# Bilinear field interaction on one core: all jobs on one half of the batch and then the other, with more product buffers

**Trace summary.** The page is one execution under the profiler, slowest core; times in us unless marked ns, Lnnn a source line. Parts: engine busy times, 40 slices in busy tenths (PEclk is TensorE's granted clock), DMA queues, the critical chain, the costliest instruction groups (busy, mean ns, idle before and its releaser), DMA issues.

```text
span 584.4 us, 21350 instructions
## 1 busy us (share of the span) xinstructions
PE 571.9 (98%) x10144; PEld 179.1 (31%) x10144; DVE 562.9 (96%) x496; ACT 12.1 (2%) x19; POOL 510.9 (87%) x123
## 2 busy tenths in 40 slices
PE   7999999999999999999999999999999999999996
PEld 3233323333323332332222332322233223332332
DVE  3999999999999999998999999899999999999995
ACT  0000000000000000000000000000000000000000
POOL 2867999699699969997899889689988998799975
PEclk9999999999999999999999999999999999999999
DMA  8999701000500001005400001530010402440011
GB/s 295 399 408 343 274 29 34 20 18 13 194 22 12 21 17 56 11 20 174 177 19 16 21 11 56 191 132 11 20 52 13 163 20 56 151 150 2 2 38 38
DMA packets 23510, 54.06 MB, mean 93 GB/s; under 512 B 2304, under 2 KB 11008, under 8 KB 23424
## 3 DMA queue, kind: packets, MB, share of 16 engines
q1 hardware_dynamic: 20832, 47.98, 23.3%
q10 hardware_dynamic: 2592, 4.72, 2.2%
HBM read 47.97 MB, written 4.72 MB: 90 GB/s over the span
## 4 chain that ended last, share of the span: by engine, by line
PE 74%; DVE 17%; DMA 4%; POOL 2%; POOLq 1%; ACT 1%; SPq 1%; issue 0%; ACTq 0%; DVEq 0%
PE tps L251 57%; DVE prod L352 17%; PE rps L305 16%; DMA mult<-x_multipliers 4%; POOL prod L237 2%; PE tps L259 1%; POOLq L97 1%; ACT sums L210 1%; SPq L164 0%; ACTq L212 0%; SPq L163 0%; SPq L144 0%; SPq L140 0%; DVEq L350 0%
## 5 line engine op out<-in xcount | busy, mean ns | idle before, releaser
L237 POOL TENSOR_TENSOR prod<-prod 128x2048 f32<-128x2048 f32 x112 | 510.0, 4609 | 65.6 <-DVE prod L352 65.6
L352 DVE TENSOR_TENSOR prod<-tps,mult 128x1024 f32<-128x1024 f32 x464 | 526.3, 1225 | 14.2 <-PE tps L251 8.3
L251 PE MATMUL tps<-xs,weights 64*32 64x512 f32 x7680 | 463.3, 592 | 5.4 <-DVE prod L352 3.3
L251 PEld LDWEIGHTS tps<-xs,weights 64*32 64x32 f32 x7680 | 128.1, 106 | 313.8 <-DVE prod L352 218.7
L305 PE MATMUL rps<-prod,ones_quad 64*32 64x512 f32 x1792 | 119.8, 589 | 1.1 <-POOL prod L237 1.0
L305 PEld LDWEIGHTS rps<-prod,ones_quad 64*32 64x32 f32 x1792 | 35.0, 107 | 63.0 <-issue 59.1
L352 DVE TENSOR_TENSOR prod<-tps,xs 128x1024 f32<-128x1024 f32 x32 | 37.4, 1227 | 0.0
L305 PE MATMUL rps<-prod,ones_pair 64*32 64x512 f32 x384 | 25.4, 589 | 0.0
L210 ACT ACTIVATE sums<-rps 128x512 f32<-128x512 f32 x18 | 10.8, 600 | 569.1 <-PE rps L305 565.3
L259 PE MATMUL tps<-xs,weights 64*32 64x512 f32 x256 | 15.4, 589 | 0.0
L305 PEld LDWEIGHTS rps<-prod,ones_pair 64*32 64x32 f32 x384 | 7.6, 107 | 13.0 <-issue 13.0
(11 more groups left out here) (1 smaller groups left out, 0.1 us busy)
## 6 DMA issues: line engine op xcount, KB each, us to landing
mult<-x_multipliers SPq DMA_DIRECT2D x21, 1024.0 KB, 8.2
xs<-x_t SPq DMA_DIRECT2D x31, 512.0 KB, 13.7
weights<-w_t SPq DMA_DIRECT2D x56, 128.0 KB, 2.7
sums_t<-sums ACTq DMA_DIRECT2D x18, 256.0 KB, 2.0
mult<-x_multipliers SPq DMA_DIRECT2D x4, 256.0 KB, 5.1
weights<-w_t SPq DMA_DIRECT2D x12, 64.0 KB, 1.8
xs<-x_t SPq DMA_DIRECT2D x2, 256.0 KB, 4.4
```

The lines of the kernel that those rows point to most:

```text
L237: nc.gpsimd.tensor_tensor(into, into, other, ALU.add).then_inc(added, 1)
L251: last = nc.tensor.matmul(tps[32 * q:32 * q + 32, buf, row, :], weights[E * row:E * row + E, slot, at:at + 32], x_part(row, k, b, c), star ...
L352: nc.vector.tensor_tensor(into, tps[:, i % TBUF], multiplier(job, h, b, c), ALU.mult).then_inc(prod_ready, 1)
```

**Timings so far.**

| what | before |
|---|---|
| time, median of 3 | 586.16 us (585.68 to 586.76) |
| the profiled execution: its time, its span | 586.17 us, 584.4 us |
| PE busy, share of span | 571.9 us, 98% |
| DVE busy | 562.9 us, 96% |
| POOL busy | 510.9 us, 87% |
| ACT busy | 12.1 us, 2% |
| DMA, read from HBM | 47.97 MB |
| granted TensorE clock | 0.999 |

**Reference program.**

```python
# x: (2048, 32, 64) float32, kernel: (64, 496, 64) float32
row, col = np.triu_indices(32, k=1)          # 496 pairs of fields
p, q = x[:, row], x[:, col]
out = jnp.einsum('bni,oni,bno->bn', p, kernel, q)
```

**Modification.** The outer order is turned round: all 68 jobs on the first half of the batch, then all on the second, with the quads of a group in falling order of the mover there. `xs` holds all 16 x tiles for one half of the batch, and the second half is loaded over the first when its last reader is done. Multipliers have three slots of half the batch. Weights are loaded once for each half, so twice in all. `prod0` has nine buffers instead of four, `prod1` five instead of three, and the sums come six halves late, fewer near the end. The loads are put in order by when their place is free and when they are needed, at most eight halves ahead (`LEAD`). The sixteen small matmuls ahead of the first job are gone. The last group's second row is copied by VectorE and stored by SyncE. The dictionaries for adds by DMA and products by GpSimd are empty, so neither is done.

```diff
-XSLOTS = XT - 2
-H0BUF = 4
-H1BUF = 3
+P0BUF = 9
+P1BUF = 5
 WBUF = 8
+MBUF = 3
-SUM_LAG = 3
+SUM_LAG = 6
+LEAD = 8
-WARM = 16
...
+DIAG = [(12, 13, 14, 15), (8, 9, 10, 11), (4, 5, 6, 7), (0, 1, 2, 3)]
+PLAIN = [("pair", 7), ("diag", 0), ("pair", 6), ("diag", 1), ("pair", 5), ("pair", 4), ("diag", 2), ("pair", 3),
+         ("pair", 2), ("diag", 3), ("pair", 1), ("pair", 0)]
+def jobs_in_order(b):
+    quads = [("quad", g, k) for g in range(FIELDS // 4 - 1, 0, -1)
+             for k in (range(2 * g) if b == 0 else range(2 * g - 1, -1, -1))]
+    spread = len(PLAIN) if b == 0 else len(PLAIN) - 1
+    out = []
+    for n, job in enumerate(quads, 1):
+        out.append(job)
+        out += [PLAIN[i] for i in range(len(PLAIN)) if min((i + 1) * len(quads) // spread, len(quads)) == n]
+    return out
-HALVES = [(n, b) for n in range(NJ) for b in range(2)]
+HALVES = [(job, b) for b in range(2) for job in jobs_in_order(b)]
+DMA_ADDS = {}
+GPSIMD_MULTIPLIES = {}
...
+def loads_in_order():
+    out = []
+    for m in range(1, NH):
+        out.append((m - WBUF, m, ("weights", m)))
+    for k in range(XT):
+        for b in range(2):
+            if (k, b) == (0, 0):
+                continue
+            users = halves_with_mover(k, b) + ([half_with_pair_multiplier(k, b)] if k % 2 else [])
+            free = -1
+            if b:
+                free = max(halves_with_mover(k, 0) + ([half_with_pair_multiplier(k, 0)] if k % 2 else []))
+            out.append((max(free, min(users) - LEAD), min(users), ("x", k, b)))
+    for i in range(1, len(MULTIPLIERS)):
+        free = halves_with_multiplier(i - MBUF)[-1] if i >= MBUF else -1
+        need = halves_with_multiplier(i)[0]
+        out.append((max(free, need - LEAD), need, ("multiplier", i)))
+    return [what for _, _, what in sorted(out)]
+def lag_of(m):
+    return min(SUM_LAG, max(1, (NH - 1 - m) // 2 + 1))
...
-        xs = sb("xs", [128, XSLOTS, BATCH])
-        mult = sb("mult", [128, 2, 2, BATCH])
+        xs = sb("xs", [128, XT, HB])
+        mult = sb("mult", [128, MBUF, 2, HB])
...
-            load_x(0, 1)
-            load_multiplier(0, 1)
-            load_weights(1)
-            load_x(1, 0)
-            load_x(1, 1)
...
+            for what in loads_in_order():
+                if what[0] == "weights":
+                    load_weights(what[1])
+                elif what[0] == "x":
+                    load_x(what[1], what[2])
+                else:
+                    load_multiplier(what[1])
+            sp.wait_ge(sums_copied[1], GROUPS_OF_SUMS)
+            sp.dma_start(out[GROUPS_OF_SUMS - 1, 1], sums[:, 1, :]).then_inc(sums_stored[1], 16)
...
-            for _ in range(WARM):
-                nc.tensor.matmul(rps[0:32, 1, 0:62], ones_quad[:, 0:32], ones_quad[:, :], start=True, stop=True)
...
+            dve.wait_ge(half_summed, NH)
+            dve.wait_ge(sums_stored[1], 16 * (GROUPS_OF_SUMS - 1))
+            nc.vector.tensor_copy(sums[:, 1, :], rps[:, 1, :]).then_inc(sums_copied[1], 1)
```

More of the change, by code:

```diff
@@ L13 @@
 XT = FIELDS // 2
-XSLOTS = XT - 2
-GROUPS = FIELDS // 4
 TBUF = 3
-H0BUF = 4
-H1BUF = 3
+P0BUF = 9
+P1BUF = 5
 WBUF = 8
+MBUF = 3
 PLACES = 16
-SUM_LAG = 3
+SUM_LAG = 6
+LEAD = 8
 SCRATCH = 4096
-WARM = 16
[L30 to L41, removed]
+DIAG = [(12, 13, 14, 15), (8, 9, 10, 11), (4, 5, 6, 7), (0, 1, 2, 3)]
@@ L42 @@
+HALVES = [(job, b) for b in range(2) for job in jobs_in_order(b)]
+NH = len(HALVES)
+JOBS = jobs_in_order(0)
 NJ = len(JOBS)
-HALVES = [(n, b) for n in range(NJ) for b in range(2)]
-GROUPS_OF_SUMS = -(-len(HALVES) // PLACES)
+GROUPS_OF_SUMS = -(-NH // PLACES)
 QUAD_CHUNKS = [(0, 0), (0, 1), (1, 0), (1, 1)]
 PLAIN_CHUNKS = [(0, 0), (0, 1)]
-MULTIPLIERS = [("quad", 7, 0), ("diag", 0, 1), ("quad", 6, 1), ("diag", 1, 0), ("quad", 5, 1), ("diag", 2, 0),
-               ("quad", 4, 1), ("quad", 3, 0), ("diag", 3, 1), ("quad", 2, 1), ("quad", 1, 0)]
@@ L55, in chunks_of @@
-def chunks_of(job):
-    return QUAD_CHUNKS if job[0] == "quad" else PLAIN_CHUNKS
+def chunks_of(m):
+    return QUAD_CHUNKS if HALVES[m][0][0] == "quad" else PLAIN_CHUNKS
+CHUNKS = [(m, h, c) for m in range(NH) for h, c in chunks_of(m)]
+QUADS = [m for m in range(NH) if HALVES[m][0][0] == "quad"]
 def chunks_before(m):
-    return sum(len(chunks_of(JOBS[n])) for n, _ in HALVES[:m])
+    return sum(len(chunks_of(p)) for p in range(m))
 def quads_before(m):
-    return sum(JOBS[n][0] == "quad" for n, _ in HALVES[:m])
@@ L67, in x_slot, with by_gpsimd, gpsimd_before, dve_before @@
-def x_slot(k):
-    return k if k < XSLOTS else k - 2
+    return sum(q < m for q in QUADS)
+DMA_ADDS = {}
+GPSIMD_MULTIPLIES = {}
+def by_gpsimd(m, h, c):
+    return (h, c) == (0, 0) and m in GPSIMD_MULTIPLIES
+def gpsimd_before(i):
+    return sum(by_gpsimd(*chunk) for chunk in CHUNKS[:i])
+def dve_before(i):
+    return i - gpsimd_before(i)
+def gpsimd_adds_before(m):
+    return sum(q < m and q not in DMA_ADDS for q in QUADS)
+def dma_adds_before(m, buf):
+    return sum(q < m and q in DMA_ADDS and n % P1BUF == buf for n, q in enumerate(QUADS))
@@ L74, in movers_of, with multiplier_of, halves_with_multiplier, halves_with_mover @@
     return (job[2] if job[0] == "quad" else 2 * job[1],)
[L77 to L89, removed]
+MULTIPLIERS = []
+for job, b in HALVES:
+    if job[0] != "pair" and job[:2] + (b,) not in MULTIPLIERS:
+        MULTIPLIERS.append(job[:2] + (b,))
+def multiplier_of(m):
+    job, b = HALVES[m]
+    return MULTIPLIERS.index(job[:2] + (b,))
+def halves_with_multiplier(i):
+    return [m for m in range(NH) if HALVES[m][0][0] != "pair" and multiplier_of(m) == i]
+def halves_with_mover(k, b):
+    return [m for m in range(NH) if HALVES[m][1] == b and k in movers_of(HALVES[m][0])]
+def half_with_pair_multiplier(k, b):
+    return HALVES.index((("pair", k // 2), b)) if k % 2 else None
+def loads_in_order():
[18 more added lines that the diff above has]
+    return min(SUM_LAG, max(1, (NH - 1 - m) // 2 + 1))
 def build(nc, x, xm, w, out):
@@ L102, in sem @@
             return ctx.enter_context(nc.semaphore(name))
-        xs = sb("xs", [128, XSLOTS, BATCH])
-        mult = sb("mult", [128, 2, 2, BATCH])
+        xs = sb("xs", [128, XT, HB])
+        mult = sb("mult", [128, MBUF, 2, HB])
         weights = sb("weights", [128, WBUF, 256])
-        prod0 = sb("prod0", [128, H0BUF, 2, 2, CH])
-        prod1 = sb("prod1", [128, H1BUF, 2, 2, CH])
+        prod0 = sb("prod0", [128, P0BUF, 2, 2, CH])
+        prod1 = sb("prod1", [128, P1BUF, 2, 2, CH])
         sums = sb("sums", [128, 2, CH])
@@ L114, in build @@
         rps = ctx.enter_context(nc.psum_tensor("rps", [128, 2, CH], f32))
-        x_loaded = [[sem(f"x_{k}_half_{b}_loaded") for b in range(2)] for k in range(XT)]
-        mult_loaded = [[sem(f"multipliers_{s}_half_{b}_loaded") for b in range(2)] for s in range(2)]
+        x_loaded = [sem(f"x_{k}_loaded") for k in range(XT)]
+        mult_loaded = [sem(f"multipliers_{s}_loaded") for s in range(MBUF)]
         first_x_loaded = [sem(f"first_x_chunk_{c}_loaded") for c in range(2)]
@@ L124, in build, with multiplier, wait_for_x, wait_for_multiplier @@
         prod_ready = sem("prod_ready")
+        taken = sem("t_taken")
+        multiplied = sem("multiplied_by_gpsimd")
         added = sem("added")
+        dma_added = [sem(f"second_products_{s}_added_by_dma") for s in range(P1BUF)]
         half_summed = sem("half_summed")
-        sums_copied = sem("sums_copied")
-        sums_stored = [sem(f"sums_{s}_stored") for s in range(2)]
+        sums_copied = [sem(f"sums_{row}_copied") for row in range(2)]
+        sums_stored = [sem(f"sums_{row}_stored") for row in range(2)]
+        def multiplier(m, h, c):
+            job, b = HALVES[m]
+            part = slice(c * CH, c * CH + CH)
+            if job[0] == "pair":
+                return xs[:, 2 * job[1] + 1, part].unsqueeze(1).to_broadcast([128, 2, CH])
+            slot = multiplier_of(m) % MBUF
+            if job[0] == "quad":
+                return mult[:, slot, h, part].unsqueeze(1).to_broadcast([128, 2, CH])
+            return mult[:, slot, :, part]
+        def wait_for_x(engine, k, b):
+            if (k, b) != (0, 0):
+                engine.wait_ge(x_loaded[k], 16 * (b + (k > 0)))
+        def wait_for_multiplier(engine, m):
+            job, b = HALVES[m]
+            if job[0] == "pair":
+                wait_for_x(engine, 2 * job[1] + 1, b)
+            elif multiplier_of(m):
+                i = multiplier_of(m)
+                engine.wait_ge(mult_loaded[i % MBUF], 16 * (i // MBUF + (i % MBUF > 0)))
         block = ctx.enter_context(nc.Block())
@@ L146, in load_multiplier, with wait_for_products @@
[L146 to L156, removed]
+            def wait_for_products(m):
+                end = chunks_before(m + 1)
+                sp.wait_ge(prod_ready, dve_before(end))
+                if gpsimd_before(end):
+                    sp.wait_ge(multiplied, gpsimd_before(end))
@@ new lines, in load_weights @@
```

(187 more changed lines are left out.)

9 lines of the change are left out of this document (removed).

**Forecast.** VectorE was taken to set the pace, with only its idle time to win: 586.16 - 3.2 (reloads) - 1.0 (mid kernel) - 1.0 (end) + 1.6 (start) = 582.6 us, range 579.5 to 584.8.

**After the run.** New time over old: 0.995, so faster.

The changed kernel takes 583.38 us (median of 5 runs, 582.35 to 584.21), the kernel before 586.55 us (585.68 to 586.76) beside it: ratio 0.995, 95% interval 0.9935 to 0.9965. It is faster by 0.5%. The profiled execution of the changed kernel, at 584.21 us, is the longest of its five, so its rows show a smaller gain (a span of 582.6 against 584.4 us) than the medians.

What follows compares the result with a forecast made beforehand.

Steps and rivals of the forecast that it cites:

- VectorE sets the pace, and only its idle time can be won: Where the change acts, VectorE's products are busy 562.91 of 584.40 us, so only its idle time can be won.
- Reloads, -3.2 us: VectorE's waits for multipliers at reloads go, since three buffers let loads be asked for at least four halves ahead: -3.2 us.
- Of the waits for TensorE and small gaps in mid kernel I take away 1.0: Mid kernel, VectorE's waits for TensorE (1.2 us beyond the first product) and small gaps shrink: -1.0 us.
- Start, +1.6 us: At the start, x_1 queued behind six weight loads (0.5 to 0.9 us) and half-clock chunks (+0.9) lose +1.6 us.
- The way to the other side, some twelve chunks at the lower clock: Loads in spurts keep TensorE at half clock, each chunk 0.6 us above VectorE's pace: about 588 us; chance of slower 0.05.
- At the end ... the second is about 1.0 us earlier: At the end, sharing the two row copies between ScalarE and VectorE makes the second about 1.0 us earlier: -1.0 us.

**Why the prediction was right in its sum and wrong in several of its terms.**

The main cause of the 0.5% gained (586.55 to 583.38 us) is VectorE's idle time in the middle. The products themselves take as long as before (562.7 against 562.9 us busy). But from the fifth product, the first of the second half (a half is one job on 1024 batch entries), to the end of the last product, VectorE takes 6.1 us less (557.47 against 563.59 us), once four new waits near the end are set aside. Two things made this. Two reloads of multipliers, asked for only 4.5 us or so ahead, had stopped VectorE for 1.63 and 1.59 us; with these loads left out of the kernel before, it took 583.88 us in place of 586.3, 2.4 us less, and this stretch was 2.8 us shorter. And the two batch halves of each pair or diag job had stood one behind the other. For two such halves TensorE has four chunks and two sums, six times 0.86 us, and is slower than VectorE's four products (5.16 against 4.53 us); with such halves put in twos again, in a variant of the changed kernel with the sums three halves late, the time rose from 580.79 to 583.48 us and the stretch by 3.2 us. 2.8 us of waits and 3.2 us are 6.0 of the 6.1.

Part of the gain is given back. Near the end VectorE waits 4.7 us more, and 2.1 us less stand behind its last product: 2.6 us net. At the start the profiled execution loses 1.7 us, but it is the longest of its five. By the medians 3.2 of the 6.1 us are kept, so 6.1 - 2.6 - 3.2 = 0.3 us are left for the start; this is an estimate, which takes the middle and the end to be alike in all executions.

Point by point:

- **VectorE sets the pace, and only its idle time can be won: right.** With idle time removed the time fell in every run, and with it put back it rose.
- **Reloads, -3.2 us: right in kind, a little too large.** Left out alone, they were worth 2.4 us by medians and 2.8 by waits, since 0.22 us of idle time remains at each place.
- **"Of the waits for TensorE and small gaps in mid kernel I take away 1.0": the kind was right, the size was not.** It was 3.2 us. The prediction read the table of waits, which lists 1.2 us in three waits behind such twos; at the other twos the gaps of some 0.15 us are too short to stand there. The distance from a pair job's first product to the next quad's (4.83 us for four products, 4.53 in a run of quads) shows them.
- **Start, +1.6 us (x_1, the x tile of the second half, 0.5 to 0.9 us late, and 0.9 us for slow chunks without the warming matmuls): borne out by the profiled execution (1.70 us), but its parts were not, and the size is open.** There x_1 came 1.3 us later than the 12.8 us that were worked out, and its wait alone set the start: with the load of x_1 ahead of the weights the second half's first product began at 12.5 us, before the old 13.57, also without the warming matmuls. The slow chunks at the start lay under this wait. In three variants with the same first loads the fifth product began 0.8, 1.4 and 2.3 us later than before, and the medians leave 0.3 us. The clock column, from which the prediction read what the warming matmuls did, reads 1.00 up to 14.6 us without them too.
- **The way to the other side, some twelve chunks at the lower clock: did not come.** In the profiled execution the first three chunks began 1.67 us apart (at 5.59, 7.26 and 8.93 us) and the fourth 0.86 us after the third. The run with four and three product buffers had the most slow ones, five or so: three at the start and two behind a pause.
- **"At the end ... the second is about 1.0 us earlier": this step failed.** The term looked only at the last copy. The copy did come 1.0 us earlier, at the same time as the first, but it is worth 0.1 us: with the sums three halves late, 7.15 us stand behind the last product, against 7.24 before, since the two stores then share one stretch of traffic that ends hardly sooner than the two stretches before. Left out was what six halves of lag do when they are worked off: two sums for each half near the end, and at one place the last sum of one PSUM group and the first of the next back to back, so that TensorE waits 1.8 us for ScalarE and VectorE loses 4.7 us in all. With the working-off moved by one half, VectorE lost 2.6 us less and the kernel took 581.38 us (ratio 0.9917); with the sums three halves late throughout, it lost none of the 4.7 us and took 580.79 us (ratio 0.9905).

So 582.6 us were forecast and 583.38 measured, within the range, and this is in part luck: a gain in the middle that was 1.9 us too small (4.2 forecast, 6.1 measured), an end that cost 2.6 us where 1.0 was to be gained, and a start that by the medians cost less than 1.6 nearly cancel. Of the change's parts, the order of the halves and the reloads made the time; the six halves of lag cost 2.6 us (583.38 against 580.79), and the nine and five buffers are worth nothing that can be told (557.80 us from fifth to last product with four and three, 557.48 with nine and five).

**What to carry to other kernels.**

When an accumulator in PSUM is shared by groups, look at the boundary in program order. Here the wait for its copies cost nothing where a quad's four chunks were sent between the last matmul of one group and the first of the next, 0.2 to 0.3 us of VectorE's time where only a short half's two were (0.21 us in the changed kernel, 0.28 and 0.21 us with the sums three halves late), and 1.8 us of TensorE's and 2.5 us of VectorE's where a catch-up put the two matmuls back to back. Where two engines have nearly the same load (here TensorE's 5.16 us against VectorE's 4.53 for two short halves, 4.30 against 4.53 for a quad's half), spread the kind of work on which the slower one changes; the table of waits did not show most of these gaps, distances between starts did. In a queue of loads sort by the time of need: six weight loads ahead of the x of the next half cost 1.4 us.

**What the runs showed of the hardware.**

- **The clock column read 1.00 while TensorE ran at half its pace.** In kernels without the warming matmuls, eight weight loads of the first chunks came 0.85 us apart, twice the 0.43 us of later, with a granted clock of 1.00 in the records. The run with four and three product buffers has both readings: the same spacing beside 1.00 (window of 7 to 10 us) and, after a pause, beside 0.50 (14.5 to 16 us).

```profile
9.06 0.25 PEld L360 LDWEIGHTS tps<-xs,weights 64*32 64x32 f32 x8 [0.60 <-issue]
...
14.66 0.25 PEld L360 LDWEIGHTS tps<-xs,weights 64*32 64x32 f32 x8 [0.60 <-issue]
15.52 0.25 PEld L360 LDWEIGHTS tps<-xs,weights 64*32 64x32 f32 x8 [0.60 <-issue]
```

The Trainium skill says (TensorE: Matmul & The Clock Gate, Part 1: The HAM clock gate) that the default state is the throttled one, that activity releases it, and that its recorded events can be unreliable. The numbers agree: 0.85 us at first and 0.43 later, and 0.85 us beside 1.00.
- **The same loads land up to 0.9 us apart.** In four kernels whose first loads are the same TensorE started the second half, for which x_1 must have landed, at 13.19, 13.78, 13.84 and 14.08 us.
- **Two stores at once end hardly earlier than one after the other.** The traffic at the end, in 40 slices, of the kernel after (578 to 582.6 us) is one stretch for both stores; before (580 to 584.4 us) there were two:

```profile
GB/s 0 0 0 0 0 0 0 0 0 0 0 0 0 0 0 0 0 0 71 321 374 445 321 392 445 356 410 374 321 374 321 36 0 0 0 0 0 0 0 0
```

```profile
GB/s 0 0 0 0 0 0 0 0 0 0 0 0 0 0 0 93 317 372 428 372 335 372 94 0 0 335 372 372 447 354 372 131 0 0 0 0 0 0 0 0
```

After, the last byte moves about 3.0 us after the first copy began (578.67 us); before, with two stretches of 0.8 us each and a gap of 0.2 us, it was 3.2 us (from 580.27 us). The Trainium skill says (DMA: Bandwidth & Descriptors, Issuing engines are not separate DMA queues) that DMAs from different engines run on the same 16 DMA engines and interleave, so that a second issuing engine saves only issue time; the 0.2 us measured here agree, and so do the 0.1 us by which the kernel with the sums three halves late is shorter behind its last product.
